# One block for cross attention, recurrence and routing softmax, half of the convolution on TensorE

### Which function is being tuned?

```python
# cross attention, one head, residual
q = norm(x) @ Wq.T + bq;  k = ctx @ Wk.T + bk
x = x + softmax(q @ k.T / 32) @ ctx
# three recurrent layers on norm(x)
for l in range(3):
    x_conv = cb + sum(xp[:, k:k + L, :] * cw[:, k] for k in range(4))   # causal, per feature
    r_t = sigmoid(x_conv @ wr.T + rb);  i_t = sigmoid(x_conv @ wi.T + ib)
    a_t = a_base ** (8 * r_t)
    b_t = sqrt(clip(1 - a_t * a_t, 1e-6)) * (i_t * x_conv)
    h = scan(a_t, b_t)                                  # along the sequence
    y = h @ wo.T;  z = y * nw * rsqrt(mean(y * y) + 1e-6)
x = x + rmsnorm(z)
# 8 experts: softmax of the router, each expert takes its 16 best of 64 tokens
affinity = softmax(norm(x) @ gate_w.T)
...
# then 16-head attention, a state space layer, 8 experts with the best two
```

### What was edited?

Cross attention, recurrence and the router's softmax become one block, `stage_front`. `front_order` lists its tasks with engine, length and needs, `plan` (moved up, else as before, with an engine "IO" for arrivals) puts them in one order with a table of hand-set priorities, `FRONT_PRIORITY` (left out here), and gives TensorE's gaps, of which 0.8 are filled with products of a tile of ones. For the second half the convolution is four accumulated products with diagonal matrices, built once per layer from the identity and the taps on DVE (first layer) or POOL; ACT copies the sum out with the bias. g moves from POOL to DVE. Epsilon is added to the variance on DVE and not on POOL. The second cut of the packed weights comes by the SP queue behind the context, not by the ACT queue. Normalisation, router and softmax of the experts' block are done per half in the new block.

```diff
+def front_order():
+    ...
+    for u in range(HALVES):
+        norm("a_", u, ("x_in", 0, u))
+        ...
+        add("a_s", 0, u, "PE", 0.7, ("a_qT", 0, u), ("a_kT", 0, u))
+        ...
+    for u in range(HALVES):
+        norm("b_", u, ("a_add", 0, u))
+        add("in", 0, u, "PE", 0.25, ("b_norm", 0, u))
+        add("inT", 0, u, "ACT", 0.43, ("in", 0, u))
+        for l in range(LAYERS):
+            x = ("norm", l - 1, u) if l else ("inT", 0, u)
+            if u == PE_CONV:
+                add("conv", l, u, "PE", 1.75, x, ("tapw", l, 0))
+                add("xc", l, u, "ACT", 0.38, ("conv", l, u))
+            else:
+                add("xc", l, u, "DVE", 1.85, x)
+            for g in range(2):
+                add(f"gate{g}", l, u, "PE", 0.45, ("xc", l, u))
+            ...
+            add("ix", l, u, "DVE", 0.42, ("sig1", l, u))
+            ...
+        norm("c_", u, ("add", 0, u))
+        add("c_x", 0, u, "PE", 0.25, ("c_norm", 0, u))
+        add("c_xT", 0, u, "ACT", 0.4, ("c_x", 0, u))
+        add("router", 0, u, "PE", 0.2, ("c_xT", 0, u))
+        add("shifted", 0, u, "DVE", 0.45, ("router", 0, u))
+        add("raised", 0, u, "ACT", 0.25, ("shifted", 0, u))
+        add("shares", 0, u, "DVE", 0.65, ("raised", 0, u))
...
+def front_plan():
+
+    return plan(front_order(), lambda name: FRONT_PRIORITY.get(front_key(name), 0.0))
...
+        def tap_matrices(eng, l):
+
+            eng.tensor_tensor(tap_w[:, l, :, :], chip.ident[:].unsqueeze(1).broadcast_to([P, TAPS, P]),
+                              chip.weight("cw")[:, l * TAPS:(l + 1) * TAPS].unsqueeze(2).broadcast_to([P, TAPS, P]),
+                              ALU.mult).then_inc(tapw_ready[l], 1)
...
             sp.dma_start(chip.ctx_n[:].rearrange("k b d -> k (b d)"), a["ctx"]).then_inc(chip.ctx_in, 16)
+            sp.dma_start(chip.w[:, W_CUT[1]:W_CUT[2]], a["pack"][:, W_CUT[1]:W_CUT[2]]).then_inc(chip.w_in[1], 16)
...
+            def fill(task):
+
+                for _ in range(int(FILL * GAPS[task] / DUMMY)):
+                    nc.tensor.matmul(bank_f[:], warm[:, 0:P], warm[:], start=True, stop=True)
...
+            for task in ORDER:
+                what, l, u = task
                 w = slice(l * D, (l + 1) * D)
...
+                if what not in ("a_x", "a_k") and task in GAPS:
+                    fill(task)
...
+                elif what == "conv":
+
+                    pe.wait_ge(tapw_ready[l], 1)
+                    pe.wait_ge(hT_ready[u], l + 1)
+                    for k in range(TAPS):
+                        last = nc.tensor.matmul(batches(bank_x[u][:, 0:HALF]), tap_w[:, l, k, :], h_of(u, TAPS - 1 - k),
+                                                start=(k == 0), stop=(k == TAPS - 1))
+                    last.then_inc(conv_ps, 1)
...
+                elif what == "xc" and u == PE_CONV:
+                    act.wait_ge(conv_ps, l + 1)
+                    nc.scalar.activation(xc[:, c], bank_x[u][:, 0:HALF], ACT.Identity, bias=chip.weight("cb")[:, l:l + 1]).then_inc(xc_ready[u], 1)
...
+                elif what == "ix":
+                    dve.wait_ge(xc_ready[u], l + 1)
+                    dve.wait_ge(sig_ready[1][u], l + 1)
+                    nc.vector.tensor_tensor(g[:, c], sig[:, 1, c], xc[:, c], ALU.mult).then_inc(ix_ready[u], 1)
...
-                stage_cross0(chip, a)
-                if "B" in stages:
-                    stage_recurrence(chip)
+            stage_front(chip, a)
```

More of the change, by code:

```diff
@@ L187, in row_stats @@
     last.then_inc(mv_ready, 1)
[L190 to L194, removed]
 def row_scaled(chip, dst, src, mv, rstd, u, done):
@@ L226, in stage_cross0, with plan, way_of @@
-def stage_cross0(chip, a):
+DRAIN = {"PE": 0.18, "ACT": 0.07, "DVE": 0.07, "POOL": 0.1, "IO": 0.0}
+DUMMY = 0.22
+def plan(tasks, prior, slack=0.02):
+    after = {name: [] for name in tasks}
+    for name, (_, _, needs, frees) in tasks.items():
+        for other in needs + frees:
+            after[other].append(name)
+    whole = {name: length + DRAIN[engine] for name, (engine, length, _, _) in tasks.items()}
+    way = {}
+    def way_of(name):
+        if name not in way:
+            way[name] = whole[name] + max((way_of(other) for other in after[name]), default=0.0)
+        return way[name]
+    for name in reversed(list(tasks)):
+        way_of(name)
+    rank = {name: way[name] + prior(name) for name in tasks}
+    left = {name: len(needs) + len(frees) for name, (_, _, needs, frees) in tasks.items()}
+    ready = {name: 0.0 for name in tasks if left[name] == 0}
+    seen, free, order, gaps = {}, dict.fromkeys(DRAIN, 0.0), [], {}
+    while ready:
+        starts = {name: max(free[tasks[name][0]], at) for name, at in ready.items()}
+        soonest = min(starts.values()) + slack
+        name = max((n for n in starts if starts[n] <= soonest), key=lambda n: rank[n])
+        engine, length, _, frees = tasks[name]
+        gaps[name] = starts[name] - max([free[engine]] + [seen[other] for other in frees])
+        free[engine] = starts[name] + length
+        seen[name] = starts[name] + whole[name]
+        order.append(name)
+        del ready[name]
+        for other in after[name]:
+            left[other] -= 1
+            if left[other] == 0:
+                ready[other] = max(seen[n] for n in tasks[other][2] + tasks[other][3])
+    assert len(order) == len(tasks)
+    return order, gaps, max(seen.values())
@@ new lines, with front_key, add, norm @@
+PE_CONV = 1
+def front_key(name):
+    return f"{name[0]}{name[1]}_{name[2]}"
+def front_order():
+    tasks = {}
+    def add(what, l, u, engine, length, *needs, frees=()):
+        tasks[(what, l, u)] = (engine, length, [n for n in needs if n is not None], [n for n in frees if n is not None])
+    def norm(st, u, *needs):
+        add(st + "stats", 0, u, "DVE", 1.0, *needs)
+        add(st + "rstd", 0, u, "POOL", 0.72, (st + "stats", 0, u))
+        add(st + "norm", 0, u, "DVE", 0.57, (st + "rstd", 0, u))
+    arrive = lambda what, length, after, u=0: add(what, 0, u, "IO", length, after)
+    arrive("x_in", 4.6, None, 0)
+    arrive("x_in", 2.3, ("x_in", 0, 0), 1)
+    arrive("ctxT_in", 0.4, ("x_in", 0, 1), 0)
+    arrive("ctxT_in", 1.6, ("ctxT_in", 0, 0), 1)
+    arrive("ctx_in", 2.7, ("ctxT_in", 0, 1))
+    arrive("w_in", 2.7, ("ctx_in", 0, 0))
+    arrive("rest_in", 6.0, ("w_in", 0, 0))
+    w_in = ("w_in", 0, 0)
+    for u in range(HALVES):
+        norm("a_", u, ("x_in", 0, u))
+        if u == 0:
+            add("bq", 0, 0, "DVE", 0.15, ("x_in", 0, 0))
+        add("a_x", 0, u, "PE", 0.25, ("a_norm", 0, u))
+        add("a_xT", 0, u, "ACT", 0.4, ("a_x", 0, u))
+        add("a_k", 0, u, "PE", 0.87, ("ctxT_in", 0, u))
+        add("a_kT", 0, u, "ACT", 0.63, ("a_k", 0, u))
+        add("a_q", 0, u, "PE", 0.45, ("a_xT", 0, u))
+        add("a_qT", 0, u, "ACT", 0.43, ("a_q", 0, u), ("bq", 0, 0))
+        add("a_s", 0, u, "PE", 0.7, ("a_qT", 0, u), ("a_kT", 0, u))
+        add("a_top", 0, u, "DVE", 0.42, ("a_s", 0, u))
+        add("a_prob", 0, u, "ACT", 0.62, ("a_top", 0, u))
+        add("a_probT", 0, u, "PE", 0.25, ("a_prob", 0, u))
+        add("a_probT_copy", 0, u, "DVE", 0.5, ("a_probT", 0, u))
+        add("a_o", 0, u, "PE", 0.7, ("a_probT_copy", 0, u), ("ctx_in", 0, 0))
+        add("a_add", 0, u, "DVE", 0.62, ("a_o", 0, u))
+    add("rates_e", 0, 0, "ACT", 0.4, w_in)
+    add("rates", 0, 0, "DVE", 0.2, ("rates_e", 0, 0))
+    add("small", 0, 0, "DVE", 0.9, w_in)
+    add("bias", 0, 0, "PE", 0.5, w_in)
+    add("neg_bias", 0, 0, "DVE", 0.3, ("bias", 0, 0), ("small", 0, 0))
+    for l in range(LAYERS):
+        add("tapw", l, 0, ("DVE", "POOL", "POOL")[l], (0.62, 1.4, 1.4)[l], w_in, ("tapw", l - 1, 0) if l else None)
+    for u in range(HALVES):
+        norm("b_", u, ("a_add", 0, u))
+        add("in", 0, u, "PE", 0.25, ("b_norm", 0, u))
+        add("inT", 0, u, "ACT", 0.43, ("in", 0, u))
+        for l in range(LAYERS):
+            x = ("norm", l - 1, u) if l else ("inT", 0, u)
[6 more added lines that the diff above has]
+                add(f"gate{g}", l, u, "PE", 0.45, ("xc", l, u))
+            for g in range(2):
+                add(f"inv{g}", l, u, "ACT", 0.37, (f"gate{g}", l, u), ("neg_bias", 0, 0) if g == 0 else ("small", 0, 0))
+                add(f"lninv{g}", l, u, "ACT", 0.32, (f"inv{g}", l, u))
+                add(f"sig{g}", l, u, "ACT", 0.32, (f"lninv{g}", l, u))
+            add("ix", l, u, "DVE", 0.42, ("sig1", l, u))
+            add("a2", l, u, "ACT", 0.38, ("sig0", l, u), ("rates", 0, 0))
+            add("left", l, u, "DVE", 0.22, ("a2", l, u))
+            add("ln", l, u, "ACT", 0.32, ("left", l, u))
+            add("root", l, u, "ACT", 0.32, ("ln", l, u))
+            add("loga", l, u, "DVE", 0.33, ("sig0", l, u), ("rates", 0, 0))
+            add("sum", l, u, "DVE", 0.64, ("loga", l, u))
+            add("step", l, u, "DVE", 0.42, ("sum", l, u))
+            add("decay", l, u, "ACT", 0.33, ("step", l, u))
```

(270 more changed lines are left out.)

395 lines of the change are left out of this document (112 added, 283 removed), and 33 rows, old and new, of the table FRONT_PRIORITY.

### What does the profiler show before the change?

One profiled execution on the slowest core, in us unless ns is written; L12 is line 12 of the kernel. 1 busy time (PEld: TensorE's weight loads), 2 busy tenths in 40 slices (PEclk: granted clock), 3 DMA queues, 4 the chain that ended last, 5 costly groups with the idle time before them and its releaser, 6 DMA issues. The chain is left out here.

```text
span 234.5 us, 3903 instructions; the slowest of 8 cores (231.9 to 234.5 us)
## 1 busy us (share of the span) xinstructions
PE 181.5 (77%) x1377; PEld 139.4 (59%) x1377; DVE 136.9 (58%) x407; ACT 119.7 (51%) x313; POOL 40.5 (17%) x87
## 2 busy tenths in 40 slices
PE   6372437758542639989879999899599999999993
PEld 6141223325220529979733454567479999999993
DVE  1426657778735351795364765875898535844322
ACT  2350195776840413223326877883278734866550
POOL 1504021110204029950030000211411001000000
PEclk9978575555755555999999999999999999999999
DMA  6999999900000000000000000000000000000000
GB/s 132 230 333 319 345 341 334 325 12 0 0 0 1 0 0 0 4 0 3 0 0 0 4 0 3 3 1 3 0 0 3 0 0 4 1 25 0 0 3 22
DMA packets 2921, 14.37 MB, mean 61 GB/s; under 512 B 324, under 2 KB 1622, under 8 KB 2134
## 3 DMA queue, kind: packets, MB, share of 16 engines
q1 hardware_dynamic: 2342, 13.26, 17.4%
q10 hardware_dynamic: 560, 0.87, 1.7%
HBM read 13.86 MB, written 0.26 MB: 60 GB/s over the span
## 5 line engine op out<-in xcount | busy, mean ns | idle before, releaser
L1620 ACT ACTIVATE d_h<-d_bk,c_w 128x256 f32<-128x256 f32 x64 | 25.1, 476 | 17.7 <-PE d_bk L1516 17.7
L1532 PE MATMUL d_bk<-c_w,d_h 128*128 128x128 f32 x256 | 31.1, 275 | 0.0
L1532 PEld LDWEIGHTS d_bk<-c_w,d_h 128*128 128x128 f32 x256 | 29.9, 192 | 0.1
L1514 PE MATMUL d_bk<-d_fT_hi,c_w_hi 128*128 128x256 f32 x64 | 19.5, 305 | 0.0
L1777 DVE SCALAR_TENSOR_TENSOR c_x<-d_bk,d_comb,c_x 128x128 f32<-128x128 f32 x32 | 9.8, 346 | 15.6 <-PE d_bk L1532 15.6
L1554 ACT ACTIVATE d_prob<-d_bk,d_negtop 128x128 f32<-128x128 f32 x64 | 17.8, 386 | 2.0 <-PE d_bk L1395 1.6
L1515 PE MATMUL d_bk<-d_fT_lo,c_w_hi 128*128 128x256 f32 x64 | 17.9, 279 | 0.0
L1516 PE MATMUL d_bk<-d_fT_hi,c_w_lo 128*128 128x256 f32 x64 | 17.9, 279 | 0.0
L1685 DVE TENSOR_REDUCE d_negtop<-d_bk 128x4 f32<-128x512 f32 x16 | 10.6, 686 | 7.9 <-PE d_bk L1385 7.9
L597 PE MATMUL b_y<-b_h,c_w 128*128 128x256 f32 x12 | 6.5, 641 | 9.7 <-DVE b_h L732 9.7
L1514 PEld LDWEIGHTS d_bk<-d_fT_hi,c_w_hi 128*128 128x128 f32 x64 | 12.1, 189 | 0.1
(11 more groups left out here) (280 smaller groups left out, 428.7 us busy)
## 6 DMA issues: line engine op xcount, KB each, us to landing
c_w<-ffn_w SPq DMA_DIRECT2D x2, 2048.0 KB, 20.3
c_gate<-ffn_gate SPq DMA_DIRECT2D x1, 2048.0 KB, 28.6
c_up<-ffn_up SPq DMA_DIRECT2D x1, 2048.0 KB, 33.4
c_down<-ffn_down SPq DMA_DIRECT2D x1, 2048.0 KB, 38.3
c_w<-pack SPq DMA_DIRECT2D x1, 1224.0 KB, 12.7
c_w<-pack ACTq DMA_DIRECT2D x1, 594.0 KB, 9.8
c_ctx_t<-ctxT SPq DMA_DIRECT2D x2, 256.0 KB, 7.8
c_ctx_n<-ctx SPq DMA_DIRECT2D x1, 512.0 KB, 11.5
```

The costliest lines, as they stand in the source:

```text
L1514: nc.tensor.matmul(bank, chip.w1_hi[:, e, inner], fT_hi[:, i % 2, :], start=True, stop=False)
L1532: last = nc.tensor.matmul(answer_bank(i, t), h[:, i % 2, m, t * P:(t + 1) * P], chip.w2[:, e * M + m, :], start=(m == 0), stop=(m == M - 1))
L1620: nc.scalar.activation(h[:, i % 2, m, :], pair(bank_h[m // 2])[:, m % 2, :], ACT.Gelu, bias=chip.weight("b1")[:, e * M + m:e * M + m + 1]) ...
```

### How long did it take before?

| | us |
|---|---|
| median of 3 runs | 236.36 (236.22 to 236.9) |
| profiled execution: time, span | 236.24, 234.5 |
| cross attention's last VectorE operation ends | 19.96 |
| recurrence: first operation, end of its last | 20.79, 71.65 |
| experts' block: first operation | 72.80 |
| affinities ready | 81.05 |

### What was predicted before the run?

Not bandwidth but layer latency, the DVE count and most of all PE's clock were taken to bound the kernel; terms of 5, 5, 4 and 1 us sum to 15, less 3 leaves 12: 224.3 us, between 219 and 230.5.

### Did it help?

New time over old: 1.213, so slower.

The changed kernel takes 286.65 us (286.26 to 287.02, 4 runs) against 236.29 us (235.69 to 236.9, 4 runs) measured beside it: a ratio of 1.213, with a 95% interval of 1.2095 to 1.2167. It is 50 us slower. The profiled execution has a span of 284.2 us on its slowest core, core 4.

What follows compares the result with a forecast made beforehand.

Steps and rivals of the forecast that it cites:

- the denser work: DVE and ACT, running near full in a shorter stretch, give 3 us back from the summed gain of 15 us.
- the second term: Clock: fill products keep PE fast for three products per layer on a half's chain, 3 x 3 x 0.6, about 5 us.
- The way to the other side: Planned fills at the slow clock take twice as long, PE overruns about 15 us, ending near 239 us; slower 0.06.
- The start: Ahead of the recurrence: the first half goes on alone until the context arrives, no block boundary between; 5 us gained.
- The taps: Convolution: second half's four taps leave DVE (5.5 us), g comes to it (2.5 us); 1 us counted.
- The tail: Last residual add to shares' end: 9.4 us becomes about 5.5, with first-half work done beforehand and no boundary; 4 us.

### Why was the prediction wrong?

**What it said.** It forecast 224.3 us (219 to 230.5) from four terms: an earlier start of the recurrence (5 us), a fast TensorE clock kept by fill products (5 us), a shorter tail up to the router's shares (4 us), and the taps taken off VectorE (1 us), less 3 us for the denser work. The kernel took 286.65 us, 50 us more than before.

**The main cause of the measured time.** The front block puts 436 fill products in TensorE's queue, 337 of them for idle time of other engines. Its loop passes the tasks of all engines and calls the fill for each, with the gap of that task's own engine. A fill takes 0.21 us, TensorE works in order, and real products wait behind them: one run of 121 fills holds up the last transposes of the recurrence for 26 us, in which VectorE, ScalarE and GpSimd are each busy for 1 us or less. With fills for TensorE's own tasks alone, 99 of them and all else unchanged, the kernel took 227.56 us, 59.1 us less. With only the 186 fills of GpSimd's tasks left out it took 249.03 us, 37.6 us less.

**The step that failed.** It is the second term, "The fill products should keep PE fast". They do: the granted clock is 1.00 through the whole front. What failed is the cost of the fills, which the sum put at nothing: the step took it for granted that they lie in TensorE's own gaps, some 25 us of them. The diff shows the condition, `task in GAPS`, which is true for every task of every engine; the plan has 132 us of such gaps, 31 us of them ahead of TensorE's tasks. The count could have been had before the run: 436 fills at the 0.22 us that the plan gives one are 96 us, where the gaps that were counted on, filled to 0.8, hold 20 us. The gap that a GpSimd task shows in such a plan is largest where GpSimd has no work, 31.6 us for one task, and says nothing of TensorE.

**The way to the other side** was named as fills that start late products, worth 15 us, but for the wrong reason: fills at the slow clock, each twice as long as counted. In the trace only the first fill is long, 634 ns; the others have 376 to 390 ns each, and follow one another at 214 ns. They came at the counted length, in more than four times the number. That the forecast named late products at all was right; the reason that it gave did not happen.

**The other terms**, read from the kernel with TensorE's own fills, core 0 against core 0 of the kernel before:
- The start: the recurrence's first input is ready at 18.7 us and not 22.4. That is 3.7 us, where 5 were counted.
- The recurrence, from there to the last add: 42.8 us and not 47.1. That is 4.3 us for clock, taps and density, where 5 + 1 - 3 = 3 were counted. The runs do not part these three, but all of the gain hangs on the clock: with no fills this stretch takes 50.3 us; the four products of a convolution, for one, take 2.94 to 3.75 us and not 1.93 to 1.97.
- The taps: with the whole convolution on VectorE again and fills for TensorE's tasks alone, the last add of core 0 ends 3.3 us later (64.8 and not 61.5 us), and the kernel took 232.3 and 232.5 us. The 1 us counted was net of the products g that VectorE takes over, which no run parts from it, and the two orders differ in their fills too; so whether 1 us was too little stays open.
- The tail, from the last add to the affinities: 6.0 us and not 9.5. That is 3.5 us, where 4 were counted.
- Not counted at all: the block boundary did not go away, it moved. It now stands between the affinities and their transpose. The transpose starts 2.4 us after they are ready; before, it started at once.

3.7 + 4.3 + 3.5 - 2.4 is 9.1 us, which is what core 0's span lost (232.4 to 223.3 us). So the forecast of 12 us, which leaves out a cost of the fills, would have been a third too high even with fills in TensorE's own gaps, and of the 62 us between forecast and measurement 59 are the fills of the other engines.

The boundary in the kernel with TensorE's own fills, timeline of core 0:

```profile
67.30 0.17 DVE L829 TENSOR_TENSOR c_aff<-b_raised,b_c_share 128x16 f32<-128x16 f32 x1
69.13 1.28 ACT L969 ACT_TABLE_LOAD   x1 [2.26 <-PEq L66]
...
69.78 0.10 POOL L1002 MEMSET c_fresh<- 32x2 f32 x1
69.94 0.47 PE L898 MATMUL c_x<-c_ident,c_aff 128*128 128x128 f32 x1 [3.75 <-POOL c_fresh L1002]
```

The first operations after the boundary come 1.7 us after the last one ahead of it, and then the transpose waits 0.8 us more for constants that GpSimd makes at the start of the experts' block. Before the change they were made there too, from 71.0 to 71.8 us on core 0, while the normalisation ran, and the transpose at 79.0 us did not wait for them.

### What carries over to other kernels?

Work that keeps an engine's clock up is not free because it is useless: on an engine that works in order it delays all that stands behind it. Count it before a run, number times length, and hold the sum against the idle time of that same engine; a fill taken from a plan must come from gaps of the engine that it runs on. And when an engine is full in a profile, look at which rows fill it before the rest: here one row with x436 named the cause, and leaving fills out showed it. A full clock alone does not mean that the engine does useful work.

### What did the runs show of the hardware?

The clock was worth more than the structure. With the same tasks in the same order, 99 fill products on PE (21 us of its time, in the gaps that the plan gives for PE) moved the granted clock between 20 and 60 us up to 1.00, where it had been 0.6 to 0.7 on core 1 and 0.50 to 0.78 on core 0, and took the kernel from 238.36 to 227.56 us, one execution each; on core 0 the affinities' transpose starts at 69.9 us and not at 78.6. Without them the rearrangement, which wins 3.4 us before the recurrence (22.4 to 19.0 us) and 2.6 us behind it (9.5 to 6.9 us), lost 3.2 us within it (47.1 to 50.3 us) and 2.4 us at the moved boundary, and came out at no gain: 238.36 us against 236.3. And the clock didn't outlast the block: with PE's own fills it is back at 0.50 from 72 to 80 us, in the selection of the experts' tokens, where no fills stand:

```profile
65.00:72.00 7.00, 2.28 (x12) 1.60 (x10) 2.96 (x19) 2.94 (x4) 0.74 (x6) 0.82 0.01 2
72.00:80.00 8.00, 5.18 (x24) 4.47 (x25) 3.26 (x14) 1.14 (x2) 4.52 (x5) 0.50 0.00 0
```

Whether fills there would pay was not tried.
